# Where the recurrent state of a graph-network kernel is put back together for the attention stage: per batch on GpSimd, or per four interleaved batches in place

## The chip, the cores and the metric

The kernel runs on one core of one Trainium2 chip. It has five engines with instruction streams of their own: TensorE (PE; its weight loads are listed apart as PEld), VectorE (DVE), ScalarE (ACT), GpSimd (POOL) and SyncE (SP, which here only starts transfers). They wait for each other by semaphores. The metric is the time of one execution on the device in microseconds (us); times before and after are medians of several runs.

## The reference

`x` is 16 batches of 512 tokens with 128 features, `adj` a 512x512 graph. Four residual layers follow each other, each on `relu(layernorm(x))`. Only the first two matter here:

```python
    h = jnp.maximum(_layernorm(x, axis=-1), 0.0)
    x = x + _L0_gnn_ref(h, adj, ...)      # two graph convolutions, then four LSTM passes, p = 1..4
    h = jnp.maximum(_layernorm(x, axis=-1), 0.0)
    x = x + _L1_gnn_ref(h, adj, ...)      # graph attention
...
        for p in range(1, MAX_SKIP + 1):
            nw = Tv // p
            wins = h[:, :nw * p, :].reshape(Bv * nw, p, Hd)
            last = _lstm_last(Wih[p - 1], Whh[p - 1], bih[p - 1], bhh[p - 1], wins)
            idx = jnp.arange(nw) * p + (p - 1)
            h = h.at[:, idx, :].set(last.reshape(Bv, nw, Hd))
```

## The kernel before

Everything stays in the on-chip memory. The first layer works with features on the 128 partitions ("column" layout) and keeps its state `h` in two arrays, `col_hi` (`Ch`) and `col_lo` (`Cl`): a rounded high part and the rest, so that products can be made of three fast passes each (lines 307 to 309). Both hold four batches interleaved: group `g`, token `t`, batch `e` of the group lie at `[g, t*4 + e]`. One batch of a group is therefore a row of 512 numbers at a step of four (16 bytes), which `mixed(t, st, lag)` picks out of the views `Chm` and `Clm`.

The last LSTM pass (p = 4, four steps s = 0..3) handles four batches of 512 tokens at once: two pairs r = 0, 1, and in each pair two groups k = 0, 1 in turn, so 16 units (r, s, k). A unit is: gate products on PE (an input part, 9 or 12 matmuls, and for s > 0 a state part of 12, which waits for the state of the unit two before), gate functions on ACT (L901), the cell on DVE (L1234, L1235, L1239, or L1230 for s = 0), a tanh on ACT (L910), and the new state on DVE in three instructions: L1246 the full value, L1257 its rounded high part, L1262 the rest. L1262 raises the semaphore `h_split`. The first cell of the next pair is done ahead, before the last state of the pair.

The graph attention then runs as a software pipeline over 16 batches; step j does on each engine what batches j, j-1, j-2, j-3 and j-4 need. What matters:

- POOL, `gat_step`: L483 adds high and low part of batch j into one buffer `HT`, then `ln_scale` (L274 to L292, eleven small instructions) makes the layer-norm factors of batch j-1. `HT` is single: the add of batch j waits until PE has transposed batch j-1 (`gat["t1"]`). The add of batch 0 is started in the last LSTM pass, after r = 0; that of batch 1 waits for its end.
- PE, `gat_step`: `back_to_rows` transposes `HT` of batch j by four transposes (L524, data as the loaded weights, the identity streamed), `rows_to_col` transposes the normalised batch j-1 back, `attend` (L681) and `project_out` (L687) serve batch j-4, four `probs_t` transposes batch j-3, L724 and L728 project batch j-1. Before `back_to_rows`, PE waits for the copy of two small columns by DVE (`gat["s1"]`, L1337).
- DVE: after the LSTM L1384 makes four diagonal blocks for the normalised graph, L1346 adds the transposed batch to x, L263 takes its statistics; L1144 and L1086 are the normalised graph's preparation.
- ACT: L300 applies the layer norm, L968 is one part of the attention's leaky relu, L957 copies the attended batch out of PE's bank.

PE runs steps 0 to 7 and the last four as straight code and steps 8 to 15 in a loop of four steps; POOL 0 to 3 straight, 4 to 15 in a loop.

## Time and profile before

| | |
|---|---|
| median of 3 runs | 924.62 us (922.53 to 926.37) |
| the profiled execution, its own time | 922.63 us |
| its span, first to last instruction | 920.9 us |
| mean granted TensorE clock | 0.959 of full speed |

The rows further down come from the profiled execution. A busy time is the sum of an engine's instructions; an engine that waits is not busy. A row in order of time gives start, length, engine, line, operation, output<-input, shape, and in brackets how long the engine stood still before it and what released it. POOL's times are rough.

### The profile page before, as it was taken

Reading aid. Unit: us, or ns where it says so; the run is one execution under the profiler, and the core shown is the slowest. Engines: PE = TensorE matmul, PEld = TensorE weight load, DVE = VectorE, ACT = ScalarE, POOL = GpSimd, SP = SyncE. Lnnn points to the kernel's source line nnn. Section 1 sums busy time; section 2 is a strip of 40 time slices with the busy share of each in tenths; the row PEclk is TensorE's granted clock in tenths of the full one; section 3 lists DMA queues with packets and bytes.
Section 4 is the critical chain, followed back from the end, with each engine's and each line's share of the span. In section 5 each row is a group of like instructions: output and inputs, shape, how many; then the busy total and the mean of one; then the engine's idle time right before and its main releaser. Section 6 shows DMA issues by size and latency. Waiting matters only on the chain.

```text
span 920.9 us, 14598 instructions
## 1 busy us (share of the span) xinstructions
PE 803.4 (87%) x3980; PEld 634.3 (69%) x3980; DVE 695.5 (76%) x1853; ACT 585.1 (64%) x1209; POOL 260.7 (28%) x753
## 2 busy tenths in 40 slices
PE   3999997889999999996699999988887865999996
PEld 3888876667779998775466666666765643777774
DVE  4688865697777777777779899877766984877874
ACT  4365533797676667653688998864443644877773
POOL 4444410000000000002645445145640005544420
PEclk9899999999999999998579999999998996999999
DMA  8400000000000000000000000001000000001101
GB/s 231 113 0 0 0 1 1 0 1 0 1 0 2 0 1 1 0 1 1 0 1 1 1 1 0 1 1 46 0 1 0 0 0 1 19 29 36 35 23 47
DMA packets 21452, 13.73 MB, mean 15 GB/s; under 512 B 749, under 2 KB 19866, under 8 KB 21402
## 3 DMA queue, kind: packets, MB, share of 16 engines
q1 hardware_dynamic: 21402, 13.13, 5.0%
q8 instruction: 23, 0.38, 0.2%
q14 instruction: 27, 0.22, 0.1%
HBM read 8.94 MB, written 4.19 MB: 14 GB/s over the span
## 4 chain that ended last, share of the span: by engine, by line
PE 57%; DVE 16%; ACT 12%; issue 10%; POOL 4%; DMA 1%; DVEq 1%; ACTq 0%; SPq 0%; POOLq 0%
PE bank L307 14%; PE bank L309 13%; PE bank L308 13%; PE bank L681 7%; PE bank L524 5%; ACT scratch_f L901 3%; PE bank L687 3%; DVE scratch_f L1246 2%; ACT scratch_f L300 2%; ACT scratch_f L910 1%; ACT scratch_f L1056 1%; DVE x_stream L1311 1%; DVE ln_stats L263 1%; POOL ln_root L286 1%; DVE scratch_r L1461 1%
## 5 line engine op out<-in xcount | busy, mean ns | idle before, releaser
L901 ACT ACTIVATE scratch_f<-bank,lstm_bias 128x512 f32<-128x512 f32 (+1 forms) x252 | 147.3, 639 | 25.2 <-PE bank L309 18.6
L524 PE MATMUL bank<-ident,scratch_f 128*128 128x128 f32 x720 | 108.8, 290 | 50.6 <-ACT scratch_f L1056 17.7
L300 ACT ACTIVATE scratch_f<-x_stream,ln_bias,ln_rstd 128x128 f32 (+1 forms) x256 | 104.9, 483 | 58.4 <-POOL ln_bias L292 58.4
L524 PEld LDWEIGHTS bank<-ident,scratch_f 128*128 128x128 f32 x720 | 85.9, 148 | 73.3 <-issue 26.4
L483 POOL TENSOR_TENSOR scratch_f<-col_hi,col_lo 128x512 f32 (+1 forms) x16 | 34.8, 2175 | 309.1 <-DVE col_lo L1262 279.5
L307 PE MATMUL bank<-col_hi,scratch_r 128*128 (+2 forms) x252 | 94.3, 374 | 6.7 <-ACT scratch_f L901 4.2
L681 PE MATMUL bank<-scratch_f 128*128 128x512 f32 (+3 forms) x256 | 95.7, 517 | 3.5 <-DVE scratch_f L1295 3.5
L307 PE MATMUL bank<-scratch_r 128*128 128x512 f32 (+4 forms) x224 | 84.5, 377 | 12.0 <-DVE state_lo L1262 8.6
L308 PE MATMUL bank<-col_lo,scratch_r 128*128 (+2 forms) x252 | 93.5, 371 | 0.0
L309 PE MATMUL bank<-col_hi,scratch_r 128*128 (+2 forms) x252 | 93.0, 369 | 0.0
L307 PE MATMUL bank<-adjT_hi,scratch_r 128*128 128x512 f32 x192 | 78.9, 411 | 11.9 <-DVE scratch_r L1400 7.6
L949 ACT ACTIVATE scratch_f<-scratch_f,soft_bias 128x512 f32<-128x512 f32 (+3 forms) x128 | 81.0, 635 | 0.9 <-issue 0.9
L309 PE MATMUL bank<-scratch_r 128*128 128x512 f32 (+4 forms) x224 | 79.0, 353 | 0.0
L308 PE MATMUL bank<-adjT_lo,scratch_r 128*128 128x512 f32 x192 | 76.0, 396 | 0.0
L309 PE MATMUL bank<-adjT_hi,scratch_r 128*128 128x512 f32 x192 | 76.0, 396 | 0.0
L681 PEld LDWEIGHTS bank<-scratch_f 128*128 128x128 f32 x256 | 46.6, 192 | 40.3 <-issue 33.8
L910 ACT ACTIVATE scratch_f<-scratch_f 128x512 f32<-128x512 f32 (+1 forms) x72 | 40.3, 588 | 53.5 <-DVE scratch_f L1239 34.4
L1246 DVE SCALAR_TENSOR_TENSOR scratch_f<-scratch_f 128x512 f32<-128x512 f32 (+1 forms) x72 | 44.8, 631 | 34.8 <-ACT scratch_f L910 34.7
L286 POOL TENSOR_TENSOR ln_root<-ln_dvar,neg_half 128x4 f32<-128x4 f32 x64 | 66.2, 1034 | 5.0
L307 PEld LDWEIGHTS bank<-col_hi,scratch_r 128*128 128x128 f32 x252 | 47.7, 189 | 17.3 <-issue 4.7
L263 DVE BATCH_NORM_STATS2 ln_stats<-x_stream 128x6 f32 (+1 forms) x256 | 55.6, 281 | 4.6 <-issue 4.1
L274 POOL TENSOR_TENSOR ln_diff<-ln_stats 128x4 f32<-128x4 f32 x64 | 16.4, 256 | 150.2 <-DVE ln_stats L263 149.8
(193 smaller groups left out, 1948.2 us busy)
## 6 DMA issues: line engine op xcount, KB each, us to landing
x_stream<-in_x SPq DMA_DIRECT2D x16, 256.0 KB, 5.3
out_x<-x_stream SPq DMA_DIRECT2D x16, 256.0 KB, 2.3
adj_rows<-in_adj SPq DMA_DIRECT2D x2, 1024.0 KB, 5.7
scratch_f<-in_L_gnn_Whh SPq DMA_DIRECT2D x1, 768.0 KB, 9.6
scratch_f<-in_L_gnn_W SPq DMA_DIRECT2D x2, 128.0 KB, 2.2
scratch_f<-in_L_gnn_Wqkv SPq DMA_DIRECT2D x1, 192.0 KB, 3.3
scratch_f<-in_L_gnn_Wg SPq DMA_DIRECT2D x2, 64.0 KB, 5.6
gat_w<-in_L_gnn_W SPq DMA_DIRECT2D x1, 64.0 KB, 2.0
```

The source lines that it names most:

```text
L263: i = dve.bn_stats(stats[:, r, c, :], X[:, bass.ds(b, 1), c, :].rearrange("p o d -> p (o d)"))
L286: pool.tensor_tensor(ln_p[:, :], ln_v[:, :], neg_half[:, :], ALU.pow).then_inc(ln_root, 1)
L300: i = act.activation(N[:, st.ring(lag, ring), c, :], X[:, bass.ds(b, 1), c, :].rearrange("p o d -> p (o d)"), ACT.Relu, bias=nbias[:, r, c ...
L307: pe.matmul(o, w[0], xv[0], start=first, stop=False)
L308: pe.matmul(o, w[0], xv[1], start=False, stop=False)
L309: return pe.matmul(o, w[1], xv[0], start=False, stop=last)
L524: mm = pe.transpose(bank[bk][:, i * P:(i + 1) * P], s, ident[:, :])
L681: mm = pe.matmul(bank[7][:, t0:T], N[:, r, c, :], PT[:, c, t0:T], start=(c == 0), stop=(c == CH - 1))
L901: i = act.activation(tile_view(TG[:, k, g, :], p), tile_view(bank[4 * k + g], p), ACT.Tanh, bias=lstm_bias[:, p - 1, g:g + 1], scale=1.0 i ...
L910: act.activation(tile_view(TC[:, k, :], p), tile_view(CC[:, k, :], p), ACT.Tanh, scale=0.5).then_inc(cell_tanh, 1)
L949: act.activation(U[:, r, c, 0:w], U[:, r, c, 0:w], ACT.Exp, bias=soft_b[:, r, c:c + 1], accum_out=den[:, r, c:c + 1]).then_inc(s["exp"], 1)
L1246: dve.scalar_tensor_tensor(out=tile_view(HF[:, k, :], p), in0=tile_view(TG[:, k, 3, :], p), scalar=1.0, in1=tile_view(TC[:, k, :], p), op0 ...
```

## The change

The sum of high and low part is no longer made per batch into `HT`. It is made in place: an array `col_sum` (`HC`) is laid over the memory of `col_hi`, and each POOL instruction adds a quarter of a group, 128 tokens of all four interleaved batches, 512 neighbouring numbers (`column_sum(g, c)`). There are 16 of them again. The eight for groups 0 and 1 are issued in the last LSTM pass, four as soon as group 0 has its last state in pair r = 0, four after group 1. The eight for groups 2 and 3 are issued one per step in steps 0 to 7 of the attention, ahead of that step's `ln_scale`; those of step 0 and 4 wait for the last state of the group. PE waits for a group's four sums and transposes one batch straight out of `col_sum`, 128 numbers at a step of four as the loaded weights. PE's steps 8 to 15 and POOL's 4 to 7 become straight code.

```diff
-        Ch = sb("col_hi", [P, NB, T], F32R)
+        with nc.sbuf_tensor("col_hi", [P, NB, T], F32R) as Ch:
+            pass
+
+        HC = sb("col_sum", [P, NB, T])
         Cl = sb("col_lo", [P, NB, T], F32R)
...
+            def column_sum(g, c):
+
+                cs = slice(c * P, (c + 1) * P)
+                pool.tensor_tensor(HCm[:, g, cs, :], Chm[:, g, cs, :].bitcast(F32), Clm[:, g, cs, :].bitcast(F32),
+                                   ALU.add).then_inc(gat["col"], 1)
+
             def gat_step(st):
-                if st.has(0):
-                    b = st.b(0)
-                    if isinstance(b, int) and b == 1:
-                        pool.wait_ge(h_split, SUB[SKIP + 1])
-
-                    if st.from_(0, 1):
-                        pool.wait_ge(gat["t1"], b)
-                    pool.tensor_tensor(HT, mixed(Chm, st, 0).bitcast(F32), mixed(Clm, st, 0).bitcast(F32),
-                                       ALU.add).then_inc(gat["col"], 1)
+                if isinstance(st.j, int) and st.j in (0, CH):
+                    pool.wait_ge(h_split, SUB[SKIP] + 4 * SKIP - 1 + st.j // CH)
+                if isinstance(st.j, int) and st.j < 2 * CH:
+                    column_sum(2 + st.j // CH, st.j % CH)
                 if st.has(1):
                     ln_scale(pool, st, 1, 1)
-            pool.wait_ge(h_split, SUB[SKIP] + 2 * SKIP)
-            pipeline(pool, 4, 4, 1, gat_step)
+            for g in range(2):
+                pool.wait_ge(h_split, SUB[SKIP] + 2 * SKIP - 1 + g)
+                for c in range(CH):
+                    column_sum(g, c)
+            pipeline(pool, 8, 4, 1, gat_step)
...
                 b = st.b(0)
-                pe.wait_ge(s["col"], b + 1)
+                if s is gat:
+                    pe.wait_ge(s["col"], st.group(0) * CH + CH)
+                else:
+                    pe.wait_ge(s["col"], b + 1)
                 if st.from_(0, 1):
                     pe.wait_ge(s["x_new"], b)
-                transposes4(0, [HT[:, c * P:(c + 1) * P] for c in range(CH)]).then_inc(s["t1"], 1)
+                h = mixed(HCm, st, 0) if s is gat else HT
+                transposes4(0, [h[:, c * P:(c + 1) * P] for c in range(CH)]).then_inc(s["t1"], 1)
...
-            pipeline(pe, 8, 4, 4, gat_step, gat_between)
+            pipeline(pe, NB, 4, 4, gat_step, gat_between)
```

On POOL, between the graph convolution (`dinv`) and the second attention step, the order of before is this; `scratch_f` is `HT`:

```order
L473 TENSOR_TENSOR dinv<-deg,neg_half 128x4 [waits deg_ready]
L483 TENSOR_TENSOR scratch_f<-col_hi,col_lo 128x512 [waits h_split]
L483 TENSOR_TENSOR scratch_f<-col_hi,col_lo 128x512 [waits gat_t1,h_split]
L274 TENSOR_TENSOR ln_diff<-ln_stats 128x4 [waits ln_stats_done]
L275 TENSOR_TENSOR ln_sum<-ln_stats 128x4
L276 TENSOR_TENSOR ln_vars<-ln_stats 128x4
```

and that of the change this (line numbers move by a few, L274 is now L278):

```order
L477 TENSOR_TENSOR dinv<-deg,neg_half 128x4 [waits deg_ready]
L482 TENSOR_TENSOR col_sum<-col_hi,col_lo 128x512 [waits h_split]
L482 TENSOR_TENSOR col_sum<-col_hi,col_lo 128x512 x3
L482 TENSOR_TENSOR col_sum<-col_hi,col_lo 128x512 [waits h_split]
L482 TENSOR_TENSOR col_sum<-col_hi,col_lo 128x512 x3
L482 TENSOR_TENSOR col_sum<-col_hi,col_lo 128x512 [waits h_split]
L482 TENSOR_TENSOR col_sum<-col_hi,col_lo 128x512
L278 TENSOR_TENSOR ln_diff<-ln_stats 128x4 [waits ln_stats_done]
```

Of the adds ahead of the first `ln_scale` there were two; now there are ten, eight of them (two runs of four) inside the last LSTM pass, and the ninth and tenth start with the last state of group 2, one unit before the pass ends, instead of after it.

On PE, the first loop step of before (step 8) begins with these rows; the first four transposes are batch 8, the next four batch 7, L681 is batch 4:

```order
L662 REGISTER_ALU [waits gat_col]
L524 MATMUL bank<-ident,scratch_f 128x128 [waits gat_x_new]
L524 MATMUL bank<-ident,scratch_f 128x128 x3
L667 REGISTER_ALU
L524 MATMUL bank<-ident,scratch_f 128x128 [waits gat_nt,ln_normed]
L524 MATMUL bank<-ident,scratch_f 128x128 x3
L675 ISA
L681 MATMUL bank<-scratch_f 128x512 [waits gat_final,gat_pt_dve,gat_pt_act]
```

and in the change every step from 5 to 15 like this:

```order
L532 MATMUL bank<-ident,col_sum 128x128 [waits gat_x_new,gat_col,gat_s1]
L532 MATMUL bank<-ident,col_sum 128x128 x3
L532 MATMUL bank<-ident,scratch_f 128x128 [waits gat_nt,ln_normed]
L532 MATMUL bank<-ident,scratch_f 128x128 x3
L693 MATMUL bank<-scratch_f 128x512 [waits gat_final,gat_pt_dve,gat_pt_act]
```

The order of the work is the same; the register instructions of the loop are gone, and the first four transposes read `col_sum`.

## Rows read from the trace of the kernel before

**Rows 1.** Windows: length, PE, PEld, DVE, ACT, POOL busy, clock, DMA; eleven attention steps.

```profile
475.00:585.00 110.00, 103.14 (x560) 70.24 (x559) 101.41 (x358) 100.35 (x222) 53.41 (x133) 1.00 0.00 1
```

**Rows 2.** Timelines of PE and DVE in attention steps, straight code and loop (parts).

```profile
478.70 3.60 PE L681 MATMUL bank<-scratch_f 128*128 128x512 f32 x8
...
487.43 1.29 PE L524 MATMUL bank<-ident,scratch_f 128*128 128x128 f32 x8 [0.26 <-DVE gat_s L1337]
488.56 3.60 PE L681 MATMUL bank<-scratch_f 128*128 128x512 f32 x8
...
557.10 1.06 PE L524 MATMUL bank<-ident,scratch_f 128*128 128x128 f32 x8 [0.61 <-DVE gat_s L1337]
558.01 3.60 PE L681 MATMUL bank<-scratch_f 128*128 128x512 f32 x8
...
567.06 1.06 PE L524 MATMUL bank<-ident,scratch_f 128*128 128x128 f32 x8 [0.61 <-DVE gat_s L1337]
...
566.65 0.16 DVE L1337 COPY gat_s<-bank 128x4 f32<-128x4 f32 x1 [0.26 <-PE bank L728]
```

**Rows 3.** Groups by shape, ACT, POOL and DVE: busy us, mean ns | idle.

```profile
L886 ACT ACTIVATE col_hi<-bank 128x512 fp32r<-128x512 f32 x8 | 8.6, 1079 | 8.6 <-PE bank L309 8.6
L1001 ACT ACTIVATE col_hi<-bank 128x512 fp32r<-128x512 f32 x6 | 3.5, 590 | 7.6 <-PE bank L309 7.6
...
L483 POOL TENSOR_TENSOR scratch_f<-col_hi,col_lo 128x512 f32 x12 | 25.8, 2150 | 28.1 <-PE bank L524 28.1
L510 POOL TENSOR_TENSOR scratch_f<-col_hi,col_lo 128x512 f32 x12 | 15.4, 1284 | 28.6 <-ACT scratch_f L1056 28.6
...
L1257 DVE CAST col_hi<-scratch_f 128x512 fp32r<-128x512 f32 x12 | 4.9, 425 | 0.3
```

**Rows 4.** Timelines of DVE, POOL and PE where LSTM pair r=0 ends.

```profile
382.83 0.69 DVE L1262 TENSOR_TENSOR col_lo<-scratch_f,col_hi 128x512 fp32r<-128x512 f32 x1
384.54 0.69 DVE L1234 SCALAR_TENSOR_TENSOR scratch_f<-scratch_f 128x512 f32<-128x512 f32 x1 [1.02 <-ACT scratch_f L901]
...
389.06 0.69 DVE L1262 TENSOR_TENSOR col_lo<-scratch_f,col_hi 128x512 fp32r<-128x512 f32 x1
389.67 0.69 DVE L1246 SCALAR_TENSOR_TENSOR scratch_f<-scratch_f 128x512 f32<-128x512 f32 x1
390.39 2.25 DVE L1257 CAST scratch_r<-scratch_f 128x512 fp32r<-128x512 f32 x1
...
389.83 2.52 POOL L483 TENSOR_TENSOR scratch_f<-col_hi,col_lo 128x512 f32<-128x512 f32 x1 [242.23 <-DVE col_lo L1262]
...
390.81 0.41 PE L308 MATMUL bank<-col_lo,scratch_r 128*128 128x512 f32 x1
391.05 0.38 PE L309 MATMUL bank<-col_hi,scratch_r 128*128 128x512 f32 x1
393.42 0.50 PE L307 MATMUL bank<-scratch_r 128*128 128x512 f32 x1 [1.99 <-DVE state_lo L1262]
```

**Rows 5.** Windows at an earlier PE pause and the attention's start (columns as rows 1).

```profile
163.00:166.00 3.00, 0.56 (x4) 0.38 (x3) 2.52 (x5) 1.15 (x3) 0.00 (x0) 1.00 0.00 0
166.00:170.00 4.00, 4.00 (x12) 3.16 (x11) 0.69 (x1) 2.07 (x3) 0.00 (x0) 0.57 0.00 0
440.00:470.00 30.00, 21.91 (x72) 15.69 (x73) 21.36 (x67) 18.90 (x41) 16.30 (x34) 0.50 0.00 1
```

**Rows 6.** Timelines of POOL, DVE and ACT at the attention's start.

```profile
429.61 2.21 POOL L483 TENSOR_TENSOR scratch_f<-col_hi,col_lo 128x512 f32<-128x512 f32 x1 [37.26 <-DVE col_lo L1262]
...
439.28 0.20 POOL L274 TENSOR_TENSOR ln_diff<-ln_stats 128x4 f32<-128x4 f32 x1
...
429.56 2.81 DVE L1384 TENSOR_TENSOR scratch_f<-adj_rows,ident 128x128 f32<-128x128 f32 x4
...
437.80 0.66 DVE L263 BATCH_NORM_STATS2 ln_stats<-x_stream 128x6 f32<-128x128 f32 x3
...
446.75 0.67 ACT L968 ACTIVATE bank<-scratch_f,gat_s1x 128x512 f32<-128x512 f32 x1
```

More of the change, by code:

```diff
@@ L76, in pipeline @@
         between(j)
-    with eng.Fori(0, (NB - start) // unroll) as i:
-        for k in range(unroll):
-            step(Step(i * unroll + (start + k), start + k, i, unroll))
+    if start < NB:
+        with eng.Fori(0, (NB - start) // unroll) as i:
+            for k in range(unroll):
+                step(Step(i * unroll + (start + k), start + k, i, unroll))
     for j in range(NB, NB + lags):
@@ L153, in program @@
         SF = sb("scratch_f", [P, 9728])
-        Chm, Clm = (t.rearrange("p (n e) t -> p n (e t)", e=MIX).rearrange("p n (t e) -> p n t e", e=MIX)
-                    for t in (Ch, Cl))
+        Chm, Clm, HCm = (t.rearrange("p (n e) t -> p n (e t)", e=MIX).rearrange("p n (t e) -> p n t e", e=MIX)
+                         for t in (Ch, Cl, HC))
         def mixed(t, st, lag):
```

## The prediction

> **What bounds the kernel now.** The change touches two places, so I read windows and timelines there. In the attention's steady part all three big engines are over 90% busy [rows 1]. One loop step takes 9.96 us from one group of transposes (L524) to the next [rows 2]. The loop that sets it is PE's own order with two handovers: eight transposes (batches j and j-1), attend, ACT's copy L957, project, the probabilities' transposes, L724, L728, DVE's copy L1337, for which PE stands still 0.61 us in loop steps and 0.26 in straight ones. The POOL add L483 is not in this loop: POOL is busy 53 of 110 us [rows 1], and PE waits there for the copy, not for the add. So what the change saves on POOL is worth nothing in the steady part; what it does to the four transposes of batch j counts.
>
> The second place is the end of pair r = 0 in the last LSTM pass [rows 4]. PE has run out of input products at 391.43 and stands still 1.99 us until L1262 has split the first state of the next pair. That state is late because of one POOL add. The add, ready at 389.83, takes 2.52 us and not 2.15, since it first waits for DVE's L1246 to end at 390.36; then L1257 takes 2.25 us where it needs 0.43 [rows 3, 4], since it waits for the add. POOL's adds and DVE's instructions exclude each other here, and whoever waits comes next. Without the add the state would be ready 1.8 us sooner and PE would hardly stop: no slack is left at this place.
>
> **The change part by part.** *The adds themselves.* A POOL add of 512 numbers at a step of 16 bytes takes 2.15 us, one of 512 neighbouring numbers (L510) 1.28 us [rows 3]. Sixteen become 0.87 us shorter each, 14 us of POOL time that nobody waits for except as told below.
>
> *Eight adds in the last LSTM pass instead of one.* The first four start when L1262 of group 0 ends, 382.83 + 0.69 = 383.5 [rows 4]. DVE is idle until 384.54, and from then on has a chain of instructions of two inputs, 0.61 us from one to the next if independent (L1262 to L1246) and 0.72 if not (L1246 to L1257). I let the two engines alternate, as rows 4 show it in both directions, with 1.27 us per add. Add 1 runs from 383.6 to 384.87, L1234 to 385.48, add 2 to 386.75, L1235 to 387.4, add 3 to 388.65, L1239 to 389.35, add 4 to 390.6, L1230 to 391.2, then the last state of pair r = 0 (L1246, L1257, L1262) to 393.1. That releases adds 5 to 8. L1246 of the next pair's first state has just begun and ends at 393.7, add 5 runs to 394.97, L1257 to 395.4, add 6 to 396.67, L1262 to 397.36. PE starts its state products at 397.4 instead of 393.42: +4.0 us. Adds 7 and 8 delay the next state to about 402.4, which PE wants only after 24 more matmuls of 0.24 us (390.81 to 391.05), at 403: hidden. From there to the end of the pass PE sets the time.
>
> PE then stands still for 6.0 us instead of 2.0, and a pause can do more than its length. In an earlier one, 3 us with 0.56 us of work, the granted clock fell from 1.00 to 0.50 (1.2 GHz instead of 2.4) soon after: a mean of 0.57 over the next 4 us, so 3.4 us of dense matmuls at the low level [rows 5]. The pause of 2.0 us in rows 4 left it up. One of 6.0 us should bring it down: 3.4 us of work at half speed, +1.7 us.
>
> Bounds for both: below, -2.0 us (the adds fall into DVE's gaps, and today's stall goes); above, POOL keeps its turn through a run of four: DVE starts at 388.6, the critical state is split at 400, +6.6 and again +1.7. I take the alternation.
>
> *Adds 9 and 10* start with the last state of group 2, one unit before the pass ends, and meet the last cell in the same pattern (its first instruction 1.7 us after L1262 began, rows 4): about 0.3 us in front of L1234 and 1.27 us behind it, +1.5. In return L1384 is free: it takes 2.81 us for four small instructions because the add of batch 1 runs beside it, 2.21 us from 429.61 [rows 6]; less 2.05 of blocking it needs 0.75. Together -0.5 us.
>
> *Start of the attention.* `ln_scale` of batch 1 begins at 439.28 although its statistics are there at 438.46, because the add of batch 2 holds POOL [rows 6]. With a 1.28 us add it begins 0.8 us sooner. ACT's L968 at 446.75 is behind it, and has other things due shortly before; I count half a microsecond, -0.5 us.
>
> *The transposes of batch j.* Four of the eight transposes now load their weights at a step of 16 bytes. No row of before shows such a load. Eight transposes take 0.91 us at full clock (557.10 to 558.01, rows 2), 0.114 each. Below, the cost is nothing, if the load has time to spare behind the streaming of the identity. The nearest rows are other engines at the same step [rows 3]: ACT's write goes from 590 to 1079 ns, 0.96 ns more per number; POOL's add from 1284 to 2150 ns, 0.85 ns more for each of its two reads. At 0.9 ns a load of 128 numbers costs 0.115 us more, four of them 0.46 us a step. Above, PE reads fp32 weights twice, as it seems to stream fp32 twice (L681 takes 0.45 us per 512 columns, an LSTM matmul 0.24, rows 2 and 4): 0.92 us a step. I take 0.46, since the price comes out alike on two engines that have little else in common. Part of it is hidden: in straight steps, which all of PE's now are, the eight transposes take 1.13 us up to L681, not 0.91 [rows 2], so PE stands 0.2 us for ACT's layer norm of batch j-1, and a longer load eats that first. Batches 5 to 15 run at full clock: 11 x 0.26 = +2.9 us. In the steps before, the clock is 0.50 [rows 5], a transpose takes twice 0.114, and the load hides.
>
> Beside this stands a rule of the Trainium skill, page "SBUF — State Buffer", in the note on cachelines: lines are 16 bytes, a new line costs extra, and fp32 can be strided by 4 for free. Read by that figure this step of exactly four would be free, and the sum would lack the 2.9 us. Rows 3 speak against it for ACT and POOL; for PE's load no row of before decides.
>
> *Straight code instead of loops.* A straight step takes 9.86 us (478.70 to 488.56), a loop step 9.96 (557.10 to 567.06) [rows 2]: the shorter wait is mostly given back to ACT. Over eight steps that is some 0.5 us at most, and the longer load uses it up; I count nothing.
>
> The sum is 4.0 + 1.7 - 0.5 - 0.5 + 2.9 = +7.6 us on the profiled execution's 922.63, so 930.2. That execution lies 2.0 us under the median of the runs, and I forecast medians: 932.2.
>
> **The rivals.** (1) *The strided load is free* and the rest holds: 4.7 - 0.5 for the straight code, 928.8. For it: the load need not be the slowest part of a transpose. Against it: the step costs ACT and POOL the same. (2) *The load reads twice*: 11 x (0.92 - 0.2) + 4.7 = +12.6, 937.2. (3) *POOL keeps its turn*: 6.6 + 1.7 - 1.0 + 2.9 = +10.2, 934.8. (4) *The adds find gaps*, the one that does not end slower: the adds run where DVE waits for ACT, today's 1.99 us stall of PE goes, and with the 1.0 us gained at the start and free loads the sum is -3.5, 921.1; with loads at their price -0.1, 924.5. It decides from the point where adds 5 and 6 no longer come ahead of L1257 and L1262. For it: DVE stands still after L1262 of every unit. Against it: a single add already caught L1257 in rows 4, and between 384.5 and 393 DVE has not four free stretches of 1.27 us.
>
> **How the numbers follow.** The forecast has 0.43, rival 1 0.22, rivals 2 and 3 0.10 each, rival 4 0.15. I call 0.5% (4.6 us) the bound under which a measurement of this kernel hardly tells a change from none. Above 929.2 lie most of the forecast (0.38), less than half of rival 1 (0.09) and rivals 2 and 3, so slower has 0.67. Rival 4 can pass below 920 only at its edge: faster 0.04, no change 0.29. The range 921 to 939 leaves out the edges of rivals 2 and 4; the forecast alone spans 928 to 937.
>
> **What would show it.** In the LSTM: the instructions L1234 to L1239, and L1257 and L1262 of the next state, up to 1.3 us longer each; PE's pause before the state products 6 us instead of 1.99; a clock of 0.50 in the microseconds after. L1384 at 0.75 us. The four weight loads from `col_sum` so slow that four transposes take 0.9 us, and steps of 10.1 to 10.2 us. If those loads last as long as others, the last term falls. If PE's pause is under 2 us, the first two fall, and if both do, the kernel is no slower and I was wrong twice.

## The result, and the profile after

The changed kernel took 929.56 us (median of 20 runs, 924.03 to 934.9) beside 923.14 us of the kernel before. The ratio of the two sets of runs is 1.0059, 95% interval 1.0039 to 1.0079; it is near the ratio of their means and not that of the medians, which would be 1.0069. The forecast was 932.2, with 921 to 939 as its range. A second measurement, among the experiments, gave medians of 927.69 beside 924.37 and a ratio of 1.0023 (1.0006 to 1.0040). So it is slower, by 2 to 6 us; whether by more than 0.5% the two measurements leave open. The two profiled executions of the change agree closely: both need 5.5 us more than that of before, counted from the last place where nothing has changed yet.

That place is where group 0's state is split in the last LSTM pass, the end of L1262 at 383.52 [rows 4] and now of L1274 (most lines have moved down by 8 to 12) at 385.02. The 1.5 us between the two lie ahead of the change, and in the second execution of the changed kernel the same instant is at 383.17. I call it T0 and count from it. In the rows of the changed kernel L1246, L1247, L1251 and L1242 are the cell's instructions (L1234, L1235, L1239 and L1230 before), and L1258, L1269 and L1274 make the new state (L1246, L1257 and L1262 before).

At the boundary of the two pairs, timelines of DVE, POOL and PE:

```profile
384.33 0.69 DVE L1274 TENSOR_TENSOR col_lo<-scratch_f,col_hi 128x512 fp32r<-128x512 f32 x1
385.10 6.39 POOL L482 TENSOR_TENSOR col_sum<-col_hi,col_lo 128x512 f32<-128x512 f32 x4 [237.64 <-DVE col_lo L1274]
386.05 0.89 DVE L1246 SCALAR_TENSOR_TENSOR scratch_f<-scratch_f 128x512 f32<-128x512 f32 x1 [1.02 <-ACT scratch_f L913]
386.86 1.78 DVE L1247 SCALAR_TENSOR_TENSOR scratch_f<-scratch_f 128x512 f32<-128x512 f32 x1
388.68 1.66 DVE L1251 SCALAR_TENSOR_TENSOR scratch_f<-scratch_f 128x512 f32<-128x512 f32 x1
390.26 1.78 DVE L1242 SCALAR_TENSOR_TENSOR scratch_f<-scratch_f 128x512 f32<-128x512 f32 x1
...
393.91 6.42 POOL L482 TENSOR_TENSOR col_sum<-col_hi,col_lo 128x512 f32<-128x512 f32 x4 [2.42 <-DVE col_lo L1274]
...
394.47 1.37 DVE L1269 CAST scratch_r<-scratch_f 128x512 fp32r<-128x512 f32 x1
395.87 1.63 DVE L1274 TENSOR_TENSOR state_lo<-scratch_f,scratch_r 128x512 fp32r<-128x512 f32 x1
...
397.56 0.79 PE L311 MATMUL bank<-scratch_r 128*128 128x512 f32 x1 [4.62 <-DVE state_lo L1274]
```

POOL and DVE alternate. A DVE instruction of 0.69 us takes 1.63 to 1.78 while a run of four adds is on, an add 1.60 (6.39 / 4) where a free one takes 1.27. The first state of the second pair is ready 12.48 us after T0 (end of L1274 at 397.50) instead of 9.84, and PE stands still 4.62 us instead of 1.99.

Windows of the same execution (columns as in rows 1) show the granted clock; the second of these rows is from the kernel before, the others from the changed one:

```profile
383.00:397.00 14.00, 9.94 (x43) 7.75 (x42) 12.59 (x13) 7.79 (x13) 9.48 (x7) 0.99 0.00 0
397.00:404.00 7.00, 7.00 (x31) 5.63 (x30) 5.16 (x9) 3.49 (x6) 0.00 (x0) 1.00 0.00 1
397.00:404.00 7.00, 6.44 (x16) 5.09 (x17) 5.67 (x8) 3.27 (x5) 3.33 (x2) 0.53 0.01 2
...
460.00:470.00 10.00, 6.46 (x25) 4.40 (x24) 7.81 (x24) 8.86 (x21) 4.36 (x13) 0.50 0.00 1
470.00:480.00 10.00, 9.74 (x27) 5.82 (x26) 6.78 (x24) 5.89 (x14) 2.13 (x9) 0.57 0.00 1
```

Right after the pause PE works at 1.2 GHz (0.53 over 7 us), 16 matmuls where the kernel before does 31. The low clock of the attention's start also lasts longer, into 470 to 480.

At the end of the pass (timelines of DVE and POOL; the first two rows are from the kernel before):

```profile
423.16 0.69 DVE L1262 TENSOR_TENSOR col_lo<-scratch_f,col_hi 128x512 fp32r<-128x512 f32 x1
428.84 0.69 DVE L1262 TENSOR_TENSOR col_lo<-scratch_f,col_hi 128x512 fp32r<-128x512 f32 x1
...
430.03 0.69 DVE L1274 TENSOR_TENSOR col_lo<-scratch_f,col_hi 128x512 fp32r<-128x512 f32 x1
430.81 2.95 POOL L482 TENSOR_TENSOR col_sum<-col_hi,col_lo 128x512 f32<-128x512 f32 x2 [30.48 <-DVE col_lo L1274]
...
432.55 1.75 DVE L1247 SCALAR_TENSOR_TENSOR scratch_f<-scratch_f 128x512 f32<-128x512 f32 x1
...
436.98 0.69 DVE L1274 TENSOR_TENSOR col_lo<-scratch_f,col_hi 128x512 fp32r<-128x512 f32 x1
437.71 0.90 DVE L1396 TENSOR_TENSOR scratch_f<-adj_rows,ident 128x128 f32<-128x128 f32 x4
438.52 0.68 DVE L1358 SCALAR_TENSOR_TENSOR x_stream<-bank,x_stream 128x512 f32<-128x512 f32 x1
```

The last cell needs 6.95 us from state to state (430.72 to 437.67), not 5.68, because adds 9 and 10 meet the cell's L1246 and L1247. L1396 takes 0.90 us where its counterpart took 2.81 [rows 6].

The steady steps: timelines of PE, and of ACT in one step.

```profile
544.27 0.75 PE L532 MATMUL bank<-ident,col_sum 128*128 128x128 f32 x4 [0.42 <-DVE gat_s L1349]
545.30 3.60 PE L693 MATMUL bank<-scratch_f 128*128 128x512 f32 x8
...
555.21 3.60 PE L693 MATMUL bank<-scratch_f 128*128 128x512 f32 x8
...
531.76 0.60 ACT L948 ACTIVATE scratch_f<-bank 128x512 f32<-128x512 f32 x1 [0.50 <-PE bank L532]
...
533.18 1.65 ACT L304 ACTIVATE scratch_f<-x_stream,ln_bias,ln_rstd 128x128 f32 x4 [0.25 <-POOL ln_bias L296]
534.74 0.71 ACT L961 ACTIVATE scratch_f<-scratch_f,soft_bias 128x512 f32<-128x512 f32 x1
```

A step takes 9.91 us from L693 to L693, as before: over ten steady steps the mean is 9.91 in both. The strided loads are longer, though (groups of a tile; minimum/median/maximum in ns):

```profile
L532 PEld LDWEIGHTS bank<-ident,col_sum x64: 195/212/227, 432.4 to 584.3; 128*128 128x128 f32 x64
...
L482 POOL TENSOR_TENSOR col_sum<-col_hi,col_lo x16: 1261/1363/1744, 385.1 to 493.4; 128x512 f32<-128x512 f32 x16
...
L532 PEld LDWEIGHTS bank<-ident,scratch_f x656: 137/141/232, 143.7 to 918.0; 128*128 128x128 f32 x164
```

### The profile page after: what moved, and what is told of

Its sections match the earlier page's. It is cut to its first block, busy times and chain, and to the rows that moved or that the text cites. A ratio compares the mean times of both kernels' runs of the same rounds, so it can differ in the third digit from the quotient of the medians.

```text
span 927.9 us, 14504 instructions
## 1 busy us (share of the span) xinstructions
PE 809.7 (87%) x3980; PEld 640.0 (69%) x3980; DVE 701.6 (76%) x1853; ACT 585.8 (63%) x1209; POOL 248.7 (27%) x753
## 4 chain that ended last, share of the span: by engine, by line
PE 57%; DVE 17%; ACT 11%; issue 10%; POOL 3%; DMA 1%; DVEq 1%; ACTq 0%; SPq 0%; POOLq 0%
PE bank L311 14%; PE bank L313 13%; PE bank L312 13%; PE bank L693 7%; PE bank L532 5%; ACT scratch_f L913 3%; PE bank L699 3%; DVE scratch_f L1258 2%; ACT scratch_f L304 2%; ACT scratch_f L922 1%; ACT scratch_f L1068 1%; DVE x_stream L1323 1%; DVE ln_stats L267 1%; DVE scratch_r L1473 1%; PE bank L736 1%
## 5 line engine op out<-in xcount | busy, mean ns | idle before, releaser
L532 PE MATMUL bank<-ident,scratch_f 128*128 128x128 f32 x656 | 99.3, 288 | 40.7 <-ACT scratch_f L1068 17.7
L532 PEld LDWEIGHTS bank<-ident,scratch_f 128*128 128x128 f32 x656 | 78.6, 147 | 61.3 <-issue 19.7
L693 PE MATMUL bank<-scratch_f 128*128 128x512 f32 (+3 forms) x256 | 97.1, 523 | 3.5 <-DVE scratch_f L1307 3.5
L311 PE MATMUL bank<-scratch_r 128*128 128x512 f32 (+4 forms) x224 | 85.9, 383 | 14.6 <-DVE state_lo L1274 11.2
L482 POOL TENSOR_TENSOR col_sum<-col_hi,col_lo 128x512 f32<-128x512 f32 x16 | 23.4, 1477 | 270.5 <-DVE col_lo L1274 270.5
L313 PE MATMUL bank<-scratch_r 128*128 128x512 f32 (+4 forms) x224 | 80.3, 359 | 0.0
L693 PEld LDWEIGHTS bank<-scratch_f 128*128 128x128 f32 x256 | 47.1, 193 | 41.2 <-issue 34.7
L278 POOL TENSOR_TENSOR ln_diff<-ln_stats 128x4 f32<-128x4 f32 x64 | 16.4, 256 | 208.3 <-DVE ln_stats L267 207.8
L1258 DVE SCALAR_TENSOR_TENSOR scratch_f<-scratch_f 128x512 f32<-128x512 f32 (+1 forms) x72 | 45.0, 634 | 34.3 <-ACT scratch_f L922 34.2
L311 PEld LDWEIGHTS bank<-scratch_r 128*128 128x128 f32 x224 | 43.6, 195 | 23.6 <-DVE state_lo L1274 14.6
```

What stands on the lines that cost most here:

```text
L311: pe.matmul(o, w[0], xv[0], start=first, stop=False)
L313: return pe.matmul(o, w[1], xv[0], start=False, stop=last)
L532: mm = pe.transpose(bank[bk][:, i * P:(i + 1) * P], s, ident[:, :])
L693: mm = pe.matmul(bank[7][:, t0:T], N[:, r, c, :], PT[:, c, t0:T], start=(c == 0), stop=(c == CH - 1))
L1258: dve.scalar_tensor_tensor(out=tile_view(HF[:, k, :], p), in0=tile_view(TG[:, k, 3, :], p), scalar=1.0, in1=tile_view(TC[:, k, :], p), op0 ...
```

## The experiments

The theory after this reading: the whole loss is made between T0 and the first attention steps, by adds that hold up DVE where PE has no slack, and by the low clock that follows PE's longer pause. First rival: strided loads and written-out code cost it in the steps. Second rival: the attention's start is to blame.

Four intervals in each profiled execution carry the readings: from T0 to the first state of the second pair, on to the last state, on to the first residual (start of L1346, now L1358, the first add of the attention's transposes to x), and on to the end of the span. Worked out from the starts and ends of these instructions, in us:

```
kernel                    to 1st state  to last  to residual  to end  ratio (95%)
before                          9.84     36.17      2.76      488.6   1
changed                        12.48     40.17      0.85      489.4   1.0059 (1.0039-1.0079)
changed, again                 12.47     40.20      0.85      489.4   1.0023 (1.0006-1.0040)
adds spread                     8.03     36.20      2.99      485.8   0.9932 (0.9906-0.9958)
end free                       12.46     38.48      0.86      488.0   1.0026 (1.0006-1.0045)
neighbour loads                12.46     40.36      0.85      489.2   1.0016 (0.9995-1.0037)
pause filled                   12.53     37.43      0.85      487.7   0.9996 (0.9977-1.0015)
before, unrolled                9.84     37.74      2.77      486.4   1.0019 (1.0001-1.0038)
adds late and spread            8.03     36.17      0.85      488.2   0.9952 (0.9930-0.9974)
before, add later               8.03     36.17      2.77      488.9   0.9951 (0.9931-0.9970)
transposes twice               12.46     39.98      0.85      486.5   1.0017 (0.9998-1.0036)
more work on ACT               12.49     39.97      0.85      489.5   1.0087 (1.0057-1.0117)
before, pause filled            9.90     36.13      2.77      487.1   1.0007 (0.9986-1.0028)
late, spread, start filled      8.02     36.21      0.85      487.5   0.9918 (0.9889-0.9946)
```

**All adds moved out of the way.** The edit of the changed kernel:

```
-                if isinstance(st.j, int) and st.j in (0, CH):
-                    pool.wait_ge(h_split, SUB[SKIP] + 4 * SKIP - 1 + st.j // CH)
-                if isinstance(st.j, int) and st.j < 2 * CH:
-                    column_sum(2 + st.j // CH, st.j % CH)
+                if isinstance(st.j, int) and st.j == 0:
+                    pool.wait_ge(h_split, SUB[SKIP] + 4 * SKIP)
+                if isinstance(st.j, int) and st.j < 3 * CH:
+                    column_sum(1 + st.j // CH, st.j % CH)
...
-            for g in range(2):
-                pool.wait_ge(h_split, SUB[SKIP] + 2 * SKIP - 1 + g)
-                for c in range(CH):
-                    column_sum(g, c)
-            pipeline(pool, 8, 4, 1, gat_step)
+            for c in range(CH):
+                pool.wait_ge(h_split, SUB[SKIP] + 2 * SKIP + 2 + c)
+                column_sum(0, c)
+            pipeline(pool, 12, 4, 1, gat_step)
```

> All sixteen adds stay, but none meets the end of pair r = 0 or the last cell: batch group 0 is summed with one add per unit of the second pair (from its third unit on), groups 1 to 3 with one add per attention step. Theory (the loss is made in the LSTM pass: state products 2.6 us later, about 3 us of low clock after the pause, 1.2 us on the last cell): all three go, and before's own pause of 1.99 us with them, so 929.6 - 2.6 - 3.0 - 1.2 - 1.8 = 921. PE's pause ahead of the state products is under 0.5 us and the clock stays at 1.00 through 390 to 425. Rival (the strided weight loads and the unrolled code cost it in the steps): within 1 us of the changed kernel, 929. Rival (one add per unit is more than DVE's slack bears): pauses of PE in the second pair, 925 or more.

Measured: 919.61 us, 0.9932 of before. Timelines of PE, POOL and DVE:

```profile
392.04 0.50 PE L311 MATMUL bank<-scratch_r 128*128 128x512 f32 x1 [0.16 <-DVE state_lo L1273]
...
395.31 1.69 POOL L482 TENSOR_TENSOR col_sum<-col_hi,col_lo 128x512 f32<-128x512 f32 x1 [247.29 <-DVE state_lo L1273]
...
428.21 3.03 DVE L1395 TENSOR_TENSOR scratch_f<-adj_rows,ident 128x128 f32<-128x128 f32 x4
```

PE's pause is 0.16 us, the second pair takes 36.20 us as before although four adds run inside it, and strided loads and written-out code are untouched: the first rival falls. L1395 meets an add again and takes 3.03 us. Of the 4.3 us that this execution gains on that of before from T0 to its end, 1.8 are the earlier state; 2.8 come after the first residual, where the clock was back sooner (the window 463 to 466 further down). Whether moving the adds brought that about is not shown.

**The end of the pass alone.** The eight adds stay at the boundary; those of groups 2 and 3 go to steps 4 to 11:

```
-                if isinstance(st.j, int) and st.j in (0, CH):
-                    pool.wait_ge(h_split, SUB[SKIP] + 4 * SKIP - 1 + st.j // CH)
-                if isinstance(st.j, int) and st.j < 2 * CH:
-                    column_sum(2 + st.j // CH, st.j % CH)
+                if isinstance(st.j, int) and st.j == 0:
+                    pool.wait_ge(h_split, SUB[SKIP] + 4 * SKIP)
+                if isinstance(st.j, int) and CH <= st.j < 3 * CH:
+                    column_sum(1 + st.j // CH, st.j % CH)
...
-            pipeline(pool, 8, 4, 1, gat_step)
+            pipeline(pool, 12, 4, 1, gat_step)
```

> The first eight adds stay as in the changed kernel; the adds of groups 2 and 3 move from the last unit and the first eight attention steps to steps 4 to 11. Theory: the last cell gets its 1.2 us back, L1396 stays free, everything at the boundary stays (pause 4.6 us, low clock after it): 929.6 - 1.2 = 928.4. Rival (the late start of the attention comes from the adds at the end of the pass and in the first steps): 925 or less. Rival (this term is nothing): 929.6.

Measured: 927.22 us, 1.0026. DVE's timeline:

```profile
431.59 0.69 DVE L1247 SCALAR_TENSOR_TENSOR scratch_f<-scratch_f 128x512 f32<-128x512 f32 x1
...
434.95 0.69 DVE L1274 TENSOR_TENSOR col_lo<-scratch_f,col_hi 128x512 fp32r<-128x512 f32 x1
```

L1247 is at 0.69 again and the second pair 1.7 us shorter: 1.27 for the last cell, the rest in the low stretch. The residual-to-end time also falls by 1.4. The whole is not told apart from the changed kernel's second measurement.

**The strided load alone.** The transposes read neighbouring columns of `col_sum`, so other columns than the reference wants are transposed:

```
-                h = mixed(HCm, st, 0) if s is gat else HT
+                h = colb(HC, st.b(0)) if s is gat else HT
```

> The four transposes of a step read 128 neighbouring numbers of the sums, not every fourth: these are other columns than the reference wants, so the output is another one; waits, adds and all else stay. Theory (the strided load costs little and the cost is hidden in a wait for the DVE copy or the layer norm): weight loads 147 ns as for the scratch tile instead of 212, steps shorter by 0 to 0.1 us, 928.5 to 929.6. Rival (the prediction's price, 0.26 us a step, is there and the unrolled code hides it): 929.6 - 2.9 = 926.7.

Measured: 926.25 us, 1.0016. Groups of the tile, and PE's timeline:

```profile
L532 PEld LDWEIGHTS bank<-ident,col_sum x64: 137/141/231, 430.9 to 582.7; 128*128 128x128 f32 x64
```
```profile
542.79 0.66 PE L532 MATMUL bank<-ident,col_sum 128*128 128x128 f32 x4 [0.42 <-DVE gat_s L1349]
```

The load falls from 212 to 141 ns and the four transposes from 0.75 to 0.66 us, yet the ten steady steps average 9.91 us as before. The strided load costs 0.09 us of PE per step and nothing of the time. The median lies near the rival's 926.7, but the steps, in which the rival puts the gain, are no shorter, and from T0 to the end the profile takes 542.9 us, as with the strided load.

**The pause filled.** In the changed kernel, PE works through the pause without use:

```
+                        if p == SKIP and r == 1 and s == 1 and k == 0:
+                            for _ in range(18):
+                                pe.matmul(bank[5][:, :], WXh[:, 0, 0:P], xs[0], start=True, stop=True)
                         if s > 0:
                             pe.wait_ge(h_split, q - 1)
```

> The changed kernel, but PE streams 18 extra matmuls of 512 columns (4.3 us at full clock) into a bank that nobody reads while it waits for the first state of the second pair; the adds stay. Theory (the pause has two prices, its length and the low clock after it): the state products start at the same time, the clock stays at 1.00 through 397 to 404, 929.6 - 3.0 = 926.6. Rival (the low clock costs nothing because PE only catches up to the next wait): 929.6. Rival (the state comes late because DVE and POOL, not because PE; filling changes nothing before, and the clock falls anyway): 929.6 with 0.50 after the pause.

Measured: 924.47 us, 0.9996. PE's timeline and windows:

```profile
390.43 4.43 PE L656 MATMUL bank<-col_hi,scratch_r 128*128 128x512 f32 x18
395.25 0.50 PE L311 MATMUL bank<-scratch_r 128*128 128x512 f32 x1 [0.39 <-DVE state_lo L1277]
```
```profile
397.00:404.00 7.00, 7.00 (x32) 5.69 (x31) 5.40 (x9) 5.12 (x9) 1.05 (x1) 1.00 0.00 1
```

The state is as late as ever (12.53), the clock stays at 1.00, and the second pair takes 37.43 us instead of 40.17. This separates the two prices of the pause: 2.64 us of lateness and 2.74 us of low clock. The ratio shows more than the second price, because the time from the residual to the end is 1.7 us shorter as well.

**The changed kernel again**, unedited:

> The changed kernel once more, unedited, so that the others of this round have it beside them. Theory (its loss is a delay in the LSTM pass plus a low clock, both in each execution): 1.006 of the kernel before, 5 to 6 us slower, with pause and low clock as in its first profile. Rival (the time of 929.6 held a share that changes from chip to chip): 1.002 or less, as in the run with neighbouring loads, whose steps took the same from the LSTM pass to the end.

Its intervals repeat the first profile within 0.1 us, so the mechanism is there each time; the ratio of 1.0023 is smaller than expected, and its interval leaves out the expected 1.006. By the number the rival, a share that changes from chip to chip, came nearer. The two profiles put their difference ahead of T0 (385.02 and 383.17), where the change does nothing; from T0 to the end both take 542.9 us. The executions of either kernel spread over 5 us and more.

**PE's steps written out in the kernel before:**

```
-            pipeline(pe, 8, 4, 4, gat_step, gat_between)
+            pipeline(pe, NB, 4, 4, gat_step, gat_between)
```

> The kernel before with PE's sixteen attention steps written out, and nothing else changed. Theory (straight code is worth some tenths of a us in all): steps of 9.86 to 9.90 us for batches 8 to 15 in place of 9.90 to 10.04, 923.1 - 0.5 = 922.6. Rival (straight code is worth the predicted price of the strided loads, 0.26 us a step, and so hid it): steps of 9.7, 923.1 - 2 = 921. Rival (written-out code is slower, its instructions have to be fetched): 924 or more.

Measured: 925.96 us, 1.0019. The steps take 9.86 to 9.96 us, as in the loop: written-out code brings nothing and hid nothing. The time fits the third rival's 924 or more, but not for that rival's reason, since the steps are not slower and from T0 to the end this execution takes 0.6 us less than that of before. The profile shows something else, in PE's timeline and windows:

```profile
395.90 0.50 PE L308 MATMUL bank<-scratch_r 128*128 128x512 f32 x1 [1.99 <-DVE state_lo L1263]
```
```profile
397.00:401.00 4.00, 4.00 (x12) 3.12 (x11) 3.06 (x5) 2.75 (x5) 0.00 (x0) 0.57 0.01 4
```

Up to here the program is that of before, and so is the pause of 1.99 us; yet in this execution the clock fell after it, and the second pair lost 1.57 us. So after the same pause of 2 us the clock stayed up in one execution and came down in another.

**Adds later still.** A fifth add goes into the second pair, and the attention's adds stand behind `ln_scale` (which comes first in each step; the old four lines ahead of it and the two loops are replaced):

```
+                if isinstance(st.j, int) and 1 <= st.j < 3 * CH:
+                    column_sum((CH + st.j) // CH, (CH + st.j) % CH)
+            for c in range(CH + 1):
+                pool.wait_ge(h_split, SUB[SKIP] + 2 * SKIP + 2 + c)
+                column_sum(c // CH, c % CH)
+            pool.wait_ge(h_split, SUB[SKIP + 1])
+            pipeline(pool, 12, 4, 1, gat_step)
```

> As the run with the adds spread, but the fifth add moves from beside L1396 (the four small additions of DVE ahead of the first residual) into the second pair, and each add of the attention stands behind the layer norm's scaling of its step. Theory (an add holds up whatever DVE instruction of two inputs it meets, so L1396's row goes from some 2.8 to 0.75 and the first residual comes 2 us sooner): 2 us under the spread run, 0.993 - 0.002 = 0.991 of the kernel before. Rival (the attention's start is set by what comes after, the clock or the layer norm): as the spread run, 0.993. Rival (five adds in the second pair eat the slack): PE pauses there, 0.995 or more.

Measured: 920.04 us, 0.9952. The first residual does come 2.2 us sooner after T0 than in the spread run (45.05 instead of 47.22), with L1394, the four additions, at 0.90. But the time from there to the end grew by 2.4: the clock came back later, as windows of the spread run (first) and of this one show.

```profile
463.00:466.00 3.00, 2.74 (x18) 2.17 (x17) 1.68 (x7) 2.19 (x7) 0.39 (x1) 0.91 0.01 3
460.00:470.00 10.00, 9.44 (x30) 6.33 (x29) 6.25 (x20) 6.85 (x16) 3.01 (x6) 0.54 0.00 1
```

In the spread run the stretch from 463 to 466 is at 0.91 already and 1.00 follows. So the gain was given back, as the first rival of this run has it.

**The kernel before, its one add later:**

```
-            pool.wait_ge(h_split, SUB[SKIP] + 2 * SKIP)
+            pool.wait_ge(h_split, SUB[SKIP] + 2 * SKIP + 2)
```

> The kernel before; its first add waits for two more units of the second pair, so it no longer meets the end of pair r = 0. Theory (today's pause of 1.99 us is this one add, caught by L1257): the state of unit 8 comes 1.8 us sooner, the pause is under 0.5 us, 923.1 - 1.8 = 921.3. Rival (the state is late for another reason, the gates or the cell): 923.1, pause as before.

Measured: 919.27 us, 0.9951. PE's timeline:

```profile
391.54 0.50 PE L307 MATMUL bank<-scratch_r 128*128 128x512 f32 x1 [0.16 <-DVE state_lo L1262]
```

The state comes 1.81 us sooner and the pause is gone: that one add made all of it. The median fell by 5.1 us, more than these 1.8.

**Twice the transposes, and more work for ACT.** Two doses on the changed kernel, one for each engine that may set the steady step:

```
+                if s is gat:
+                    transposes4(0, [h[:, c * P:(c + 1) * P] for c in range(CH)])
                 transposes4(0, [h[:, c * P:(c + 1) * P] for c in range(CH)]).then_inc(s["t1"], 1)
```
```
                     ln_apply(act, st, 0, 1, 4)
+                    if st.from_(0, 1):
+                        act.wait_ge(act_padded, 2 * st.b(0))
+                    for i in range(2):
+                        act.activation(act_pad[:, 8 * i:8 * i + 8], ident[:, 0:8], ACT.Copy).then_inc(act_padded, 1)
```

> The changed kernel with the four strided transposes of each attention step done twice (the same columns into the same bank), some 0.45 us more for PE in each of 16 steps at full clock. Theory (the steady steps are not set by PE's own order but by ACT, which waits under 1 us a step, so PE has slack for the strided loads): steps stay at 9.9 us, the whole is within 1.5 us of the changed kernel (1.002 to 1.006 of before). Rival (PE's order sets the step, as the prediction had it, and the strided loads were paid by the written-out code): 11 to 15 steps longer by 0.3 to 0.45 us each, +4 to +6 us, 1.008 or more.

> The changed kernel with two tiny copies more (8 columns each) on ACT at the end of each attention step, some 0.4 us, into a tile that nobody reads. Theory (ACT sets the step): every steady step longer by most of that, 0.3 to 0.4 us, so 10.2 to 10.3 us, +4 to +6 us in all, 1.008 or more of before. Rival (PE's order sets it): steps stay at 9.9 us, 1.002 to 1.006. If both this and the doubled transposes lengthen the step, the step is a ring through both engines.

Measured: 925.45 us, 1.0017, and 933.46 us, 1.0087. The timeline of PE with the doubled transposes:

```profile
540.50 1.23 PE L532 MATMUL bank<-ident,col_sum 128*128 128x128 f32 x8 [0.43 <-DVE gat_s L1351]
542.01 3.60 PE L695 MATMUL bank<-scratch_f 128*128 128x512 f32 x8
...
551.94 3.60 PE L695 MATMUL bank<-scratch_f 128*128 128x512 f32 x8
```

and of ACT and PE with ACT's two copies:

```profile
527.49 1.65 ACT L305 ACTIVATE scratch_f<-x_stream,ln_bias,ln_rstd 128x128 f32 x4 [0.36 <-POOL ln_bias L297]
529.05 0.29 ACT L1009 ACTIVATE act_pad<-ident 128x8 f32<-128x8 f32 x2
529.25 0.71 ACT L963 ACTIVATE scratch_f<-scratch_f,soft_bias 128x512 f32<-128x512 f32 x1
...
539.81 3.60 PE L695 MATMUL bank<-scratch_f 128*128 128x512 f32 x8
549.90 3.60 PE L695 MATMUL bank<-scratch_f 128*128 128x512 f32 x8
```

PE's group grows from 0.75 to 1.23 us, and ten steady steps average 9.95 us, some 0.03 more. ACT's copies push the next instruction back by 0.20 us (529.05 to 529.25), half of what was expected, and the ten steps average 10.11, 0.20 more: all of it. So ACT's work sets the step, together with what ACT itself waits for (0.50 us for PE's transposes of the probabilities and 0.25 for POOL, in the rows of ACT above), and the transposes of batch j have at least 0.45 us to spare. DVE, as busy as ACT [rows 1], was given no dose; whether the ring runs through it too is open.

The ratio of 1.0087 cannot be laid to ACT's copies, though it is what the theory forecast. In this profile T0 comes at 391.19, 6 us later than in the changed kernel, and from T0 to the end it takes 542.8 us, as without the copies: the 0.20 us a step are there, but the clock came back sooner at the attention's start (first steps 9.46 us apart instead of 11.77). Why the part ahead of T0 is longer is open. The steps are the evidence, not the ratio.

**The pause of the kernel before filled** (as above, with 7 matmuls instead of 18):

> The kernel before, with 7 extra matmuls (1.7 us) in PE's pause of 1.99 us ahead of the first state of the second pair. Theory (in some executions of the kernel before, too, the clock falls after this pause, as it did in the profile of the written-out one, where the next units took 2 us more): median 1 to 2 us lower, 0.998 to 0.999 of before, fewer executions above 925, and the clock at 1.00 through 395 to 405. Rival (2 us of pause leave the clock alone, as in the first profile of before, so its length is all it costs): 1.000.

Measured: 924.94 us, 1.0007, its executions from 921.4 to 929.25, no narrower. The state products start 0.37 us after the fill, at 9.96 us from T0. A gain of 1 us or more in the median is not seen, and the interval reaches down to 0.9986 at most: the low clock after the short pause cannot account for much of what an execution of the kernel before takes.

**The attention's start filled too.** The run with the adds late and spread, with PE kept at work by `fill` (matmuls into a bank that nobody reads) ahead of seven waits, 60 matmuls in all; two of the places (with them PE got one wait more, for `adjT_lo`, which holds it 0.78 us once):

```
+            def fill(n, bk):
+                for _ in range(n):
+                    pe.matmul(bank[bk][:, :], gcn_wh[:, 0, :], Cl[:, 0, :], start=True, stop=True)
...
                 if j == 0:
+                    fill(16, 3)
                     prepare(A_HAT)
...
+                    if st.j == 1:
+                        fill(12, 3)
```

> The run with the adds late and spread, and PE given extra matmuls that nobody reads in its waits between the end of the LSTM pass and the fourth attention step (16 + 12 + 7 + 7 + 5 + 8 + 5 of 0.24 us). Theory (the 30 to 40 us at half clock at the start of the attention are a price of PE's gaps, and the 2 us that the earlier residual gained there were lost to a clock that came back later): the clock stays at 1.00 through most of 430 to 470, the fifth step begins 3 us or more sooner, 0.990 or less of before. Rival (that stretch is set by DVE, ACT and POOL, and PE's clock is no matter): 0.995, as without the fill. Rival (the fill stands in the way where a wait is shorter than thought): 0.997 or more.

Measured: 917.75 us, 0.9918. Its windows:

```profile
440.00:450.00 10.00, 9.22 (x50) 7.05 (x49) 8.61 (x27) 4.97 (x11) 5.18 (x12) 1.00 0.00 0
450.00:460.00 10.00, 5.56 (x28) 3.49 (x26) 7.30 (x26) 7.96 (x18) 4.32 (x14) 0.92 0.00 1
460.00:470.00 10.00, 9.45 (x29) 6.57 (x29) 6.25 (x22) 7.28 (x16) 2.67 (x5) 0.57 0.01 2
```

The clock holds at 1.00 through 450 and nearly to 460, but falls where the fill ends, and the steps of 460 to 470 are as slow as without it. The residual-to-end time is 0.7 us shorter, not 3: up to 460 that stretch is mostly not set by PE. This version has the lowest median, but its interval overlaps that of the spread run. Both beat both kernels; the medians lie 5.2 us (spread) and 6.4 us (this one) under the kernel before.

## Why the prediction was right or wrong, point by point

The forecast held in place and sign, and its sum of +7.6 stands beside 5.5 us in the profiles. One term was too high, one too low, one was undone further on, and one step was wrong. That the sum came so near is in part luck: its terms were too high by 4.4 us in all and too low by 2.3. The forecast also stands on 924.62, the median of three runs, which is 1.5 us above that of the twenty.

*The state products, +4.0: the mechanism was right, the size 2.6.* The alternation came as described (L1247, L1251, L1242, and L1269, L1274 of the next state, each some 1 us longer than alone). Without an add the state is ready at 8.03 (the spread run), with one at 9.84, in the changed kernel at 12.48. The prediction took the first number as 1.8 under the second, and 1.81 was measured. What was too high is the price of the six adds ahead of that state: I laid them end to end with DVE's instructions, 1.27 us each, 5.8 us against a state without adds. They cost 4.45 us, 0.74 each. The Trainium skill, page "SBUF — State Buffer", section "SBUF: two separate sides", calls the pair of ports that DVE and GpSimd share an exclusive lock, held for the whole instruction; DVE's 0.69 us grown to 1.78 beside an add of 1.27 agrees in the main. Not to the letter: the first run of four adds, with three of DVE's instructions between them, took 6.39 us, where 4 x 1.27 + 3 x 0.69 would be 7.15. The prediction had 7.0 for this run (383.6 to 390.6), and this is where part of its excess lies.

*The clock, +1.7: right in kind, measured 2.7* (40.17 less 37.43 with the pause filled). The clock stayed low for some 7 us, about twice the 3.4 us of dense matmuls that I took from the earlier pause [rows 5].

*Adds 9 and 10, -0.5: right.* The last cell lost 1.27 us (1.5 predicted), and the way from the last state to the first residual went from 2.76 to 0.85, -1.91 (-2.05 predicted): -0.6 together.

*The attention's start, -0.5: right and then undone.* The rows fit the predicted way. Two rows of the changed kernel, timelines of POOL and ACT, stand against 439.28 and 446.75 in rows 6:

```profile
444.97 0.20 POOL L278 TENSOR_TENSOR ln_diff<-ln_stats 128x4 f32<-128x4 f32 x1 [0.25 <-DVE ln_stats L267]
...
452.43 0.69 ACT L980 ACTIVATE bank<-scratch_f,gat_s1x 128x512 f32<-128x512 f32 x1 [0.73 <-DVE gat_s1x L1352]
```

Counted from the first residual (438.52, before 432.29), `ln_scale` of batch 1 begins at 6.45 us instead of 6.99, waits for its statistics and no longer for the add, and L980 comes at 13.91 instead of 14.46. From the residual to the first L693 the time fell by 0.5 us too (36.51 to 35.97), but the next step took 11.77 us instead of 9.90, because the clock came back later; the sum from residual to end is +0.8. That the clock's return could shift was not in the working.

*The strided loads, +2.9: wrong, measured 0.* Here the step that failed was the first: "The loop that sets it is PE's own order with two handovers". The evidence was a PE that waits little, 0.26 or 0.61 us, but ACT waits little as well, 0.50 and 0.25 us a step. The two doses decide: 0.48 us on PE changes the step by some 0.03, 0.20 on ACT by 0.20. The order that sets the step runs through ACT, and the transposes of batch j are not on it. The load itself was also overpriced: 71 ns more (141 to 212), 0.55 ns per number and not 0.9. The Trainium skill, page "SBUF — State Buffer", in the note on cachelines, lets fp32 be strided by 4 for free. The rows disagree, though the time did come out as by that rule, for another reason. So rival 1, at 928.8, had the right outcome of this term, if not its reason, and lies nearer to the measured 929.56 than the forecast.

*Written-out code, 0: right.*

The four measured terms between T0 and the residual, 2.64 + 2.73 + 1.27 - 1.91, make 4.73, which is 53.50 less 48.77; with 0.8 after it, 5.5.

What stays open: why executions of one kernel spread over 5 to 11 us (a part is the clock early on: the two profiled executions of the changed kernel differ by 1.85 us at T0, and the granted clock was 0.74 and 0.83 from 10 to 30 us, 0.91 and 0.96 from 140 to 180), and why the later add of the kernel before gained 5.1 us in the median and 1.5 in the profile. That it takes away a clock fall which some executions have was a guess, and the filled pause did not bear it out.

## What to carry to other kernels

Before work is moved to an idle engine, look at whose instructions it holds up: these eight adds were off every queue that mattered and still cost 5 us, because they held up DVE at the one place where PE had no slack; one add per unit, two units later, cost nothing. To find what sets a loop, don't go by which engine waits least: add a known dose to each candidate and see whose dose appears in the period, and read it from the steps, since the total can move for other reasons. A pause of PE has two prices, its length and the clock after it, and useless matmuls in the pause tell them apart.

## What the runs showed of the hardware

- The clock came back at different times for the same work. From 463 to 469 PE was busy for 5.7 of 6 us in the spread run and in the run with late adds alike, and the stretch from 456 to 463 was the same in both within 0.1 us; in the one the clock was at 0.91 from 463 to 466 and 1.00 after, in the other it stayed at 0.50 until 469. What decides is not shown.
- With more work for PE the end came closer in one execution: with its transposes doubled the changed kernel's residual-to-end time was 486.5 us instead of 489.4, and the clock returned sooner (first steps 9.75 us apart instead of 11.77; 0.68 from 460 to 470 instead of 0.50, and 1.00 from 470 to 480 instead of 0.57). Whether the added work did that is not shown, since the clock returned at different times for the same work too.
- The conversion L1269, with one input, was also held up beside adds (1.37 us instead of 0.43, and 2.25 in rows 4, where it is L1257).
